# Scores of the second attention in f32r parts on two halves of the array's rows

## The diff under test

Q and K are split into two f32r parts instead of three bf16 parts, and three terms of 16 rows (48 in all) instead of six (96). Even heads stand on rows 0 to 50 of `qs` and `ks`, odd heads on rows 64 to 114. Where two entries of a first pass fit one bank, the heads h and h + 2 share it and DVE takes both minima with one instruction; 48 entries a group become 40. Turns of an even and an odd head are issued in twos, both products first and the masks behind. The second scores are issued in twos, two units ahead, and the turns of two units together. The ones rows of `ks` come by DMA instead of a memset.

```diff
@@ -49,9 +49,12 @@
 HD1 = 16
 G1 = H1 // HG
 SCALE1 = float(HD1) ** -0.5
-TERMS = ("HH", "HM", "MH", "HL", "LH", "MM")
+TERMS = ("HH", "HL", "LH")
+PARTS = "HL"
 SPLIT = 3
 KS = len(TERMS) * HD1
+SIDES = 2
+SIDE_AT = P // SIDES
 ITEMS = HG * TT
 E = 8
 INTER1 = 176
 ...
-        part_q = {c: parted.tile("part_q" + c, [P, KT, T], BF16) for c in "HML"}
-        part_k = {c: parted.tile("part_k" + c, [P, KT, T], BF16) for c in "HML"}
+        part_q = {"H": parted.tile("part_qH", [P, KT, T], F32R)}
+        part_k = {"H": parted.tile("part_kH", [P, KT, T], F32R)}
         staged = Region(keep.at)
 ...
+        att = r1.tile("att", [P, TT, D], F32)
+        ot = r1.tile("ot", [P, T], F32)
+        rows = r1.tile("rows", [SPLIT * HG, T], F32R)
 ...
-        qs = rs.tile("qs", [KS + SPLIT, H1, T], BF16)
-        ks = rs.tile("ks", [KS + SPLIT, H1, T], BF16)
+        qs = rs.tile("qs", [P, H1 // SIDES, T], F32R)
+        small_at = Region(rs.at - 2 * KT * T * SIZE[F32R])
+        part_q["L"] = small_at.tile("part_qL", [P, KT, T], F32R)
+        part_k["L"] = small_at.tile("part_kL", [P, KT, T], F32R)
+        ks = rs.tile("ks", [P, H1 // SIDES, T], F32R)
         assert rs.at <= rm.at
         xb = behind.tile("xb", [P, KT, T], BF16)
 ...
-        PASS = [(n, c) for n in range(ITEMS) for c in range(len(key_chunks(n // HG)))]
+        def entry_width(n, c):
+            return key_chunks(n // HG)[c][1]
+        def entry_heads(n, c):
+            return (0, 2) if 2 * entry_width(n, c) <= BANK else (0,)
+        PASS = [(i * HG + h, c) for i in range(TT) for c in range(len(key_chunks(i)))
+                for h in range(HG // len(entry_heads(i * HG, c)))]
         PASS_ENDS, ROWS_LATE, O_AT = (0, 38, 85, 133), 5, 5
         FIXED_COST = 120
@@ -470,7 +486,7 @@
         def pass_units():
             unit = [FIXED_COST + query_cols(*QUADS[u // HG])[1] - query_cols(*QUADS[u // HG])[0] for u in range(NU)] * G1
-            entry = [FIXED_COST + key_chunks(n // HG)[c][1] for n, c in PASS]
+            entry = [FIXED_COST + len(entry_heads(n, c)) * entry_width(n, c) for n, c in PASS]
 ...
@@ -689,24 +700,27 @@
                 for side, parts in enumerate((part_q, part_k)):
                     sp.wait_ge(p1_parts, LAST_PART[side][mt] + 1)
-                    for n, part in enumerate("HML"):
+                    for n, part in enumerate(PARTS):
                         sp.dma_start(scratch[side, n, mt * P:(mt + 1) * P, :],
-                                     parts[part][:, mt, :]).then_inc(s_scratch[mt], 16)
+                                     f32(parts[part][:, mt, :])).then_inc(s_scratch[mt], 16)
             def to_stack(g):
                 for side, stack in enumerate((qs, ks)):
                     for i, term_ in enumerate(TERMS):
-                        rows_ = scratch[side, "HML".index(term_[side]), g * HG * HD1:(g + 1) * HG * HD1, :]
-                        sp.dma_start(stack[i * HD1:(i + 1) * HD1, g * HG:(g + 1) * HG, :],
-                                     rows_.rearrange("(h r) t -> r h t", r=HD1)).then_inc(s_stack[g], 16)
+                        rows_ = scratch[side, PARTS.index(term_[side]), g * HG * HD1:(g + 1) * HG * HD1, :]
+                        for odd in range(SIDES):
+                            at = odd * SIDE_AT + i * HD1
+                            sp.dma_start(f32(stack[at:at + HD1, g * (HG // SIDES):(g + 1) * (HG // SIDES), :]),
+                                         rows_.rearrange("(m b r) t -> b r m t", b=SIDES, r=HD1)[odd]
+                                         ).then_inc(s_stack[g], 16)
             to_scratch(0)
-            sp.wait_ge(s_scratch[0], 16 * 2 * SPLIT)
+            sp.wait_ge(s_scratch[0], 16 * SCRATCH_DMAS)
             to_stack(0)
             to_scratch(1)
             to_stack(1)
-            sp.wait_ge(s_scratch[1], 16 * 2 * SPLIT)
+            sp.wait_ge(s_scratch[1], 16 * SCRATCH_DMAS)
             sp.wait_ge(s_combt, 1)
             sp.dma_start(shares, combt[:]).then_inc(s_shares, 16)
@@ -728,8 +742,10 @@
             for g in range(G1):
                 sp.wait_ge(a_min, turn_count(("R", g)))
                 for n in range(SPLIT):
-                    sp.dma_start(qs[KS + n:KS + n + 1, g * HG:(g + 1) * HG, :],
-                                 rows[n * HG:(n + 1) * HG, :]).then_inc(a_dma, 16)
+                    for odd in range(SIDES):
+                        at = odd * SIDE_AT + KS + n
+                        sp.dma_start(f32(qs[at:at + 1, g * (HG // SIDES):(g + 1) * (HG // SIDES), :]),
+                                     f32(rows[n * HG + odd:(n + 1) * HG:SIDES, :])).then_inc(a_dma, 16)
             for pair in range(TT // 2):
                 sp.wait_ge(f_add, pair + 1)
 ...
-            pool.memset(ks[KS:KS + SPLIT, :, :], 1.0).then_inc(s_ones, 1)
-            pool.wait_ge(s_ones, 1)
+            pool.memset(f32(rows[0:SPLIT, :]), 1.0).then_inc(s_unit, 1)
+            pool.wait_ge(s_unit, 1)
+            for odd in range(SIDES):
+                at = odd * SIDE_AT + KS
+                pool.dma_start(f32(ks[at:at + SPLIT, :, :]), f32(rows[0:SPLIT, :]).rearrange("s (m t) -> s m t", m=1).broadcast_to(
+                    [SPLIT, H1 // SIDES, T])).then_inc(s_ones, 16)
 ...
@@ -1321,29 +1332,16 @@
             normalise(3)
-            def last_part(c):
-                side, mt, half = QK1[c]
-                parts, cols = part_q if side == "q" else part_k, half_cols(half)
-                dve.wait_ge(p1_mid, c + 1)
-                dve.tensor_tensor(parts["L"][:, mt, cols], diff[:, c % 2, :], parts["M"][:, mt, cols],
-                                  ALU.subtract).then_inc(p1_parts, 1)
             for c in range(2 * KT * HALVES):
                 side, mt, half = QK1[c]
                 parts, scale = (part_q, -SCALE1) if side == "q" else (part_k, 1.0)
                 at = CHUNKS1.index(QK1[c])
                 dve.wait_ge(p1_h, at + 1)
-                if c >= 2:
-                    dve.wait_ge(p1_parts, c - 1)
-                dve.scalar_tensor_tensor(out=diff[:, c % 2, :], in0=ps[:, chunk1_bank(at), :], scalar=scale,
-                                         in1=parts["H"][:, mt, half_cols(half)],
-                                         op0=ALU.mult, op1=ALU.subtract).then_inc(p1_diff, 1)
+                dve.scalar_tensor_tensor(out=parts["L"][:, mt, half_cols(half)], in0=ps[:, chunk1_bank(at), :],
+                                         scalar=scale, in1=f32(parts["H"][:, mt, half_cols(half)]),
+                                         op0=ALU.mult, op1=ALU.subtract).then_inc(p1_parts, 1)
                 if c == 1:
                     transposed(1, 1)
-                if c % (2 * KT) > 0:
-                    last_part(c - 1)
-                if c % (2 * KT) == 2 * KT - 1:
-                    last_part(c)
             def by_expert(n):
 ...
-            def minimum(dst, ready, width, bank):
+            def minimum(entry, ready, bank):
+                n, c = entry
+                heads = entry_heads(n, c)
+                scores_ = ps[:, bank, 0:len(heads) * entry_width(n, c)].rearrange("p (h k) -> p h k", h=len(heads))
                 dve.wait_ge(a_sc, ready)
-                dve.tensor_reduce(dst, ps[:, bank:bank + -(-width // BANK), :].rearrange("p b n -> p (b n)")[:, 0:width],
-                                  AX_X, ALU.min).then_inc(a_min, 1)
+                dve.tensor_reduce(low[:, c, n:n + heads[-1] + 1:2], scores_, AX_X, ALU.min).then_inc(a_min, 1)
             def first_group_minimum(k):
-                n, c = PASS[k]
-                minimum(low[:, c, n:n + 1], k + 1, key_chunks(n // HG)[c][1], first_bank(k))
+                minimum(PASS[k], k + 1, first_bank(k))
             def minima_parts(g):
 ...
@@ -1740,15 +1740,31 @@
                 ins = pe.transpose(ps[:, 0, t * E:(t + 1) * E], lgt[:, t * P:(t + 1) * P], ident[0:E, 0:E])
             ins.then_inc(s_lg, 1)
-            def first_pass(g, n, c, bank):
+            def first_products(g, n, c, bank):
                 i, h = n // HG, g * HG + n % HG
                 k0, m = key_chunks(i)[c]
-                last = c == len(key_chunks(i)) - 1
-                ins = mm(ps[:, bank, 0:m], qs[0:KS, h, i * P:(i + 1) * P], ks[0:KS, h, k0:k0 + m], True, not last)
-                if last:
-                    ins = mm(ps[:, bank, m - P:m], identb[:], maskb[:], False, True)
+                last, heads = is_masked(n, c), entry_heads(n, c)
+                for k, of in enumerate(heads):
+                    r, m_ = stack_rows(h + of, KS), (h + of) // SIDES
+                    ins = mm(ps[:, bank, k * m:(k + 1) * m], qs[r, m_, i * P:(i + 1) * P],
+                             ks[r, m_, k0:k0 + m], k == 0, not last and of == heads[-1])
                 return ins
+            def is_masked(n, c):
+                return c == len(key_chunks(n // HG)) - 1
+            def first_mask(n, c, bank):
+                heads, m = entry_heads(n, c), entry_width(n, c)
```

(102 more changed lines are left out.)

## The computation

```python
q = split_heads(x @ w_q)
k = split_heads(x @ w_k)
v = split_heads(x @ w_v)
scale = 1.0 / np.sqrt(D_HEAD).astype(np.float32)
scores = jnp.einsum('bhqd,bhkd->bhqk', q, k) * scale
scores = jnp.where(causal, scores, -jnp.inf)
probs = jax.nn.softmax(scores, axis=-1)
attn = jnp.einsum('bhqk,bhkd->bhqd', probs, v)
...
return x + shared_out.reshape(Bs, Ss, Hs) + routed.reshape(Bs, Ss, Hs)
```

## The kernel as it stood

| What | us |
|---|---|
| Median of 3 runs | 713.9 (711.21 to 716.13) |
| The profiled execution, own time / span | 715.46 / 713.7 |
| PE, DVE, ACT, POOL busy in the span | 674.2, 542.4, 454.8, 206.7 |
| Memset of the ones rows of `ks` (POOL, L844) from 478.62 | 13.75 |
| Row transfers `qs<-rows` in the chain of waits, at | 566.87, 602.54, 636.37, 669.28 |
| Each of these row transfers | 1.83 to 1.87 |

### Profiler output for the unedited kernel

How to read it: one execution, slowest core, us unless ns; L and a number is a source line. 1 busy time by engine, 2 the same in 40 slices (tenths; PEclk the granted TensorE clock), 3 DMA queues, 4 the chain that set the end, 5 groups by cost and what they waited for, 6 DMA issues and landing times.

```text
span 713.7 us, 11635 instructions
## 1 busy us (share of the span) xinstructions
PE 674.2 (94%) x4232; PEld 495.6 (69%) x4232; DVE 542.4 (76%) x948; ACT 454.8 (64%) x909; POOL 206.7 (29%) x233
## 2 busy tenths in 40 slices
PE   7999999999999999999999999998979898999796
PEld 4788888788888888888888888786634443333225
DVE  6588888798987788887889993868577787787303
ACT  2687676787776878766877871647332365666673
POOL 4233121351322233213221126735173411212120
PEclk9999999999999999999999999999998999999999
DMA  5200102100101101100000106206998000000001
GB/s 192 93 1 1 30 17 53 61 2 15 28 4 52 62 1 31 16 16 0 2 16 16 16 17 178 59 1 147 209 204 150 2 1 2 1 3 1 1 1 60
DMA packets 18712, 31.45 MB, mean 44 GB/s; under 512 B 4392, under 2 KB 9512, under 8 KB 18528
## 3 DMA queue, kind: packets, MB, share of 16 engines
q1 hardware_dynamic: 18224, 28.35, 16.4%
q0 software_dynamic: 432, 2.36, 1.6%
HBM read 28.72 MB, written 4.24 MB: 46 GB/s over the span
## 4 chain that ended last, share of the span: by engine, by line
PE 78%; DVE 10%; ACT 4%; issue 3%; POOL 3%; DMA 2%; SPq 1%; POOLq 0%; DVEq 0%; ACTq 0%
PE ps L1494 67%; PE ps L1611 10%; DVE low L1381 3%; POOL xhid L873 2%; ACT pt L1116 1%; DMA qs<-rows 1%; DVE xhid L1439 1%; DVE xn L1163 1%; ACT prob L1008 1%; DVE stats L1145 1%; DVE acc L1305 1%; SPq L731 1%; DMA acc<-x 1%; PE ps L1780 0%; PE ps L1509 0%
## 5 line engine op out<-in xcount | busy, mean ns | idle before, releaser
L1022 ACT ACTIVATE pth<-ps 128x512 fp32r<-128x512 f32 x144 | 84.2, 599 | 53.4 <-PE ps L1611 39.5
L788 POOL CAST oh<-on 128x512 fp32r<-128x512 f32 x32 | 26.2, 818 | 291.9 <-DVE on L1282 184.5
L1381 DVE TENSOR_REDUCE low<-ps 128x1 f32<-128x512 f32 (+3 forms) x192 | 95.8, 550 | 19.1 <-PE ps L1494 18.9
L1266 DVE TENSOR_TENSOR ptl<-ps,pth 128x512 fp32r<-128x512 f32 x144 | 96.7, 684 | 16.0 <-ACT pth L1022 15.6
L1116 ACT ACTIVATE pt<-ps 128x512 f32<-128x512 f32 (+3 forms) x192 | 81.4, 496 | 42.9 <-PE ps L1494 42.1
L1255 DVE TENSOR_REDUCE nmin<-ps 128x1 f32<-128x640 f32 (+6 forms) x88 | 89.8, 1022 | 18.2 <-PE ps L1494 17.5
L1008 ACT ACTIVATE prob<-ps,nmin 128x128 f32<-128x128 f32 (+7 forms) x128 | 94.2, 746 | 12.7 <-DVE nmin L1255 12.5
L1194 DVE COPY_PREDICATED w<-from_on,lut_sb 128x544 f32<-128x544 int16 x120 | 98.5, 857 | 0.1
L981 ACT ACTIVATE from_on<-idxb,below 128x544 bf16<-128x544 bf16 x120 | 85.1, 746 | 0.7 <-DVE w L1194 0.7
L1611 PE MATMUL ps<-ident,prob 128*128 128x128 f32 x576 | 82.0, 273 | 0.0
L1611 PEld LDWEIGHTS ps<-ident,prob 128*128 128x128 f32 x576 | 66.5, 141 | 8.1 <-DVE ptl L1266 0.4
(11 more groups left out here) (220 smaller groups left out, 1529.3 us busy)
## 6 DMA issues: line engine op xcount, KB each, us to landing
rbc<-sums SPq DMA_DIRECT2D x16, 256.0 KB, 3.8
qs<-scratch SPq DMA_DIRECT2D x24, 128.0 KB, 9.7
ks<-scratch SPq DMA_DIRECT2D x24, 128.0 KB, 11.2
wq_st<-wqk SPq DMA_DIRECT2D x4, 640.0 KB, 5.9
idx_st<-idx SPq DMA_DIRECT2D x4, 544.0 KB, 4.5
wo_st<-wo SPq DMA_DIRECT2D x4, 512.0 KB, 3.6
share<-shares SPq DMA_DIRECT2D x4, 512.0 KB, 7.6
acc<-x SPq DMA_DIRECT2D x2, 512.0 KB, 4.5
```

The costliest lines, as they stand in the source:

```text
L788: pool.tensor_copy(oh[:, u % 2, :], on[:]).then_inc(osplit, 1)
L1022: act.activation(pth[:, b % PT_RING, :], src, ACT.Copy).then_inc(tr_h, 1)
L1266: dve.tensor_tensor(ptl[:, b % PT_RING, :], ps[:, T_BANK + ENTRY_NO[key] % 2, :], f32(pth[:, b % PT_RING, :]), ALU.subtract).then_inc(tr_l, 1)
L1381: dve.tensor_reduce(dst, ps[:, bank:bank + -(-width // BANK), :].rearrange("p b n -> p (b n)")[:, 0:width], AX_X, ALU.min).then_inc(a_min, 1)
```

## Measured

The edit cost 9.2% of the run time.

The changed kernel took 779.91 us (772.87 to 783.6, 4 runs) beside 713.46 us for the kernel before: a ratio of 1.0918, 95% interval [1.083, 1.1006]. It is slower by some 66 us. The profiled execution took 778.58 us with a span of 776.5 us and a mean granted TensorE clock of 0.914; before it was 0.992.

A forecast was written before the change was run, and what follows sets the result against it. It took PE to bound the stretches where second attention runs beside the next group's minima, with DVE close behind. 713.9 - 10 (three stretches) - 2 (first group's scores) = 702 us, 689 to 716 in 8 of 10 cases.

The forecast's parts named there:

- PE bounds it, at full clock: Second attention beside the next group's minima: of a 33.83 us stretch PE is busy 30.46 us, DVE close behind at 26.81.
- An even and an odd head's products run side by side: Score products on different halves of the array's rows: each pair gives back up to a large part of one 381-390 ns product.
- PE saves 6 to 8 us a stretch: Second attention beside the next group's first scores: paired products cut PE's time by 6 to 8 us in each stretch.
- 3.3 us less a stretch, 10 us in all: Three stretches of second attention beside next minima: each falls to about 30.5 us, 3.3 us less, 10 us together.
- Merged minima: DVE's first-pass minima: merging narrow heads saves about 0.15 us a pair, 1.2 us a group; stretch floor about 25.6 us.
- The last stretch is set by ACT and stays: Behind the third stretch only weighing and exponentials are left, ACT busy 21.57 of 30.72 us; no change expected.
- The part ahead gives 1 to 2 us, the larger scratch lies off the path: First group's scores beside the experts save 1 to 2 us; scratch, a third larger in bytes, was listed among mostly off-path items.
- The other side: Slower case, 722 us: 188 ns loads not overlapping, multi-pass narrow f32r, waits; 8 us from products; slower by over 1% 0.16.

## Looking back

### Why the prediction was wrong

The main cause of the measured outcome is the granted clock of TensorE in the second attention. The change halves the rows on which each score product stands (48 and 51 instead of 96 and 99), and with so few rows in use the clock falls to half for most of the stage: the mean went from 0.98 to 0.69, and the stage from 145.0 to 199.7 us. Two pairs of runs show it. The kernel before, with nothing changed but 48 and 51 rows in its products, took 764.6 us (one run) beside 717.6 us, at a mean clock of 0.72 in the stage. The changed kernel with the even and the odd heads on the same 48 and 51 rows took 828.6 us (one run) at 0.58, and with each product on 96 and 102 rows 753.3 us at 0.91; in neither can two products run side by side. Not shown is whether the clock falls for the rows themselves or for the short pauses, some 0.1 us each, that appear wherever a product of 48 rows and a mask of 128 rows follow each other.

The prediction was 702 us with a range of 689 to 716 us. Its steps:

- "PE bounds it, at full clock": right for the kernel before, but the full clock was carried over to the changed kernel as if it were a property of the stage. This is the step that failed. All terms of the sum were durations at 2.4 GHz; no term and no rival let the clock move.
- An even and an odd head's products run side by side: right. At full clock a pair of 512 columns in f32r took 0.50 us on two halves and 0.73 us one after the other on all filled rows.
- PE saves 6 to 8 us a stretch: mis-sized. The bf16 pair of before took only 0.60 us, so a pair saved 0.10 us: f32r takes back more than half of what the overlap gives. In the second group's stretch PE was busy for 44.35 us at a mean clock of 0.68, as an estimate 30 us of full-clock time, where it was 30.46 us before: nothing saved.
- 3.3 us less a stretch, 10 us in all: not seen. Weighted by the granted clock the stage takes 199.73 x 0.69 = 138 us of full-clock time, against 144.96 x 0.98 = 142 us before. As an estimate that is a gain of 4 us, if all of the stage went by PE's clock. The kernel's time didn't get it: at half clock PE alone sets the pace, and DVE, which was to be the bound, was busy for 28.05 of 48.82 us.
- Merged minima: 687 ns for two heads of 256 columns and 419 ns for two of 128, against 2 x 417 and 2 x 284 ns. Right in size, but of no use while DVE waits for PE.
- The last stretch is set by ACT and stays: wrong. From the last row transfer to the end it took 57.89 us instead of 44.42 us, at a clock of 0.71 instead of 0.95, with ACT busy for 24.69 instead of 24.32 us.
- The part ahead gives 1 to 2 us, the larger scratch lies off the path: wrong. The first group's rows landed at 576.77 us instead of 568.74 us, 8.0 us later. In the chain the last scratch write ends at 513.4 us, the shares for the experts land at 525.8 us (before 522.3 us), and the row path became longer in all four groups. What makes up the rest of the 8.0 us wasn't traced.
- The other side was put at 722 us, by loads that don't overlap and scores issued only two ahead. That was the right side, but far from enough, and by other means. The order isn't what costs: with the old order on the two halves (second scores one by one, three ahead) the kernel took 795.8 us in one run, 16 us more than in twos.

The row path is in the chain of waits. Before, for the second group:

```profile
600.60 0.68 DVE rows L1418
...
601.92 0.57 SPq L731
...
602.54 1.83 DMA qs<-rows
```

After, for the same group:

```profile
615.97 1.21 DVE rows L1418
...
617.81 0.56 SPq L747
...
619.62 0.56 SPq L747
...
620.22 1.82 DMA qs<-rows
```

Six issues instead of three and a copy that widens bf16 to f32r make it 6.07 us from the start of the copy to the landing, instead of 3.77 us.

What stays open: with each product on all filled rows (96 and 102) and everything else of the change kept, the kernel took 753.3 us, 36 to 38 us above the kernel before. The part ahead has 7.2 us of it (rows landed at 575.99 us). In the stage PE was busy for 151.0 instead of 126.6 us at a clock of 0.91 instead of 0.98, for 912 products of the same kinds of widths instead of 936; weighted by the clock that is 176.11 x 0.91 = 160 us against 142 us. The order doesn't account for it (751.8 us with the old one). Two things in its trace can. PE paused for 13.2 us in all at the row transfers instead of 6.2 us, and each of the four stretches at half clock, 31 us together, begins at such a pause. With the transfers started earlier the pauses fell to 9.2 us, one of the four stretches at half clock was gone and another twice as long, and the time was 752.1 us: the pauses are a likely cause of these falls of the clock, but removing part of them gave no time back. Besides, at full clock a pair of f32r products took 0.73 us where a bf16 pair took 0.60 us; the loads of f32r parts take 203 to 208 ns on the mean instead of 97 ns. f32r parts were not tried alone, so how the loss in the stage divides among these stays open.

### What to carry to other kernels

A duration read from a trace holds at the clock of that trace; ask of every change to a matmul's shape whether it leaves the array as full as it was, and put the half clock among the rivals. Packing two small products side by side saved array time and lost more through the clock: 48 and 51 rows a product cost 47 to 50 us, even where nothing else changed. Look at the granted clock by stretch before at any wait: from 560 us on DVE's minima waited 55.8 us for PE instead of 18.9 us and ACT's exponentials 97.5 us instead of 42.1 us, and behind both stood PE at a mean clock of 0.69. And a busy PE in the profile can hide pauses: compare how far apart the starts of the same products are.

### What the runs showed of the hardware

- A PE that the profile shows busy without a pause can stay at half clock. With products of 48 and 51 rows in bf16 it was so busy for 20.00 of 20 us at a granted clock of 0.50, over 60 us on end; with 96 and 99 rows and the same instructions the stage ran at 0.98.
- In bf16 at full clock, a mask on 128 rows started 0.25 us behind a product of 384 columns on 48 rows and 0.17 us behind one on 96 rows; the next product started 0.16 us behind the mask instead of 0.05 us.
- Two f32r products of 512 columns at full clock took 0.50 us on two halves of the rows and 0.73 us one after the other; two bf16 products one after the other took 0.60 us.
- At PE busy shares of 0.86 to 0.94 of the stage, and 0.87 before, the mean clocks in the stage were 0.98 (bf16, 96 and 99 rows), 0.91 (f32r, 96 and 102), 0.72 (bf16, 48 and 51), 0.69 (f32r, 48 and 51, in pairs side by side), 0.62 (the same mostly one by one) and 0.58 (the same all one by one).
- It went back to full in between (20 us at 1.00 from 592 us in the changed kernel), so the same code ran at both levels within one execution.
